# A decoder layer in fp32: the cross attention's weighted context rows as three fp32r passes

**Trace summary.** The page is one execution under the profiler, slowest core; times in us unless marked ns, Lnnn a source line. Parts: engine busy times, 40 slices in busy tenths (PEclk is TensorE's granted clock), DMA queues, the critical chain, the costliest instruction groups (busy, mean ns, idle before and its releaser), DMA issues.

```text
span 385.4 us, 9038 instructions
## 1 busy us (share of the span) xinstructions
PE 371.9 (97%) x3006; PEld 288.4 (75%) x3006; DVE 317.9 (82%) x776; ACT 256.6 (67%) x805; POOL 166.2 (43%) x181
## 2 busy tenths in 40 slices
PE   8889999999999999999999999999999999999975
PEld 7768778778877877787777887788787877677422
DVE  3988879968997799869997799869986998766995
ACT  3866676766767567756677666766776668725664
POOL 3574535543554345535553355535563534511000
PEclk9999999999999999999999999999999999999999
DMA  7400000001000100001000100000000000000003
GB/s 248 148 15 2 2 0 2 3 1 43 2 0 3 42 0 0 0 0 41 0 0 0 41 0 0 0 6 35 0 0 0 27 2 2 2 2 0 0 2 109
DMA packets 7191, 7.50 MB, mean 19 GB/s; under 512 B 1281, under 2 KB 5121, under 8 KB 7169
## 3 DMA queue, kind: packets, MB, share of 16 engines
q1 hardware_dynamic: 6736, 6.69, 5.6%
q10 hardware_dynamic: 432, 0.52, 0.4%
HBM read 6.16 MB, written 1.05 MB: 19 GB/s over the span
## 4 chain that ended last, share of the span: by engine, by line
PE 81%; DVE 8%; ACT 6%; issue 3%; POOL 1%; POOLq 0%; DVEq 0%; ACTq 0%
PE o_bank L497 15%; PE turned_bank L488 14%; PE score L478 14%; PE acc_bank L504 7%; PE side_bank L447 4%; ACT prob L759 4%; PE q_bank L447 3%; PE q_bank L449 3%; PE q_bank L448 3%; PE side_bank L555 3%; PE side_bank L448 3%; PE side_bank L449 3%; DVE h_max L1265 2%; PE side_bank L551 2%; PE score L609 2%
## 5 line engine op out<-in xcount | busy, mean ns | idle before, releaser
L1309 POOL TENSOR_TENSOR prob<-prob,rinv 128x512 f32<-128x512 f32 x128 | 133.6, 1045 | 165.3 <-DVE rinv L943 165.0
L759 ACT ACTIVATE prob<-score,negmax 128x256 f32<-128x256 f32 x252 | 117.2, 473 | 38.9 <-DVE negmax L939 37.2
L946 DVE COPY pT<-turned_bank 128x512 f32<-128x512 f32 x124 | 84.4, 681 | 22.3 <-PE turned_bank L488 20.7
L939 DVE TENSOR_REDUCE negmax<-score 128x2 f32<-128x512 f32 x126 | 85.8, 681 | 3.2 <-PE score L478 1.1
L488 PE MATMUL turned_bank<-ident,prob 128*128 128x128 f32 x496 | 76.8, 277 | 0.3 <-DVE pT L946 0.3
L497 PE MATMUL o_bank<-pT,v_sb 128*64 128x256 f32 x504 | 68.3, 392 | 0.0
L488 PEld LDWEIGHTS turned_bank<-ident,prob 128*128 128x128 f32 x496 | 56.5, 141 | 9.8 <-issue 1.0
L931 DVE TENSOR_TENSOR q_lo<-q_bank,q_hi 128x512 fp32r<-128x512 f32 x63 | 43.3, 689 | 12.0 <-ACT q_hi L750 10.3
L759 ACT ACTIVATION_READ_ACCUMULATOR prob<-score,negmax 128x1 f32 x252 | 51.4, 204 | 0.0
L478 PE MATMUL score<-q_hi 64*128 64x256 f32 x252 | 42.2, 329 | 3.3 <-ACT prob L759 2.7
L497 PEld LDWEIGHTS o_bank<-pT,v_sb 128*64 128x64 f32 x504 | 30.5, 136 | 19.6 <-issue 8.2
(11 more groups left out here) (242 smaller groups left out, 613.2 us busy)
## 6 DMA issues: line engine op xcount, KB each, us to landing
c_sb<-in_ctx_dram SPq DMA_DIRECT2D x8, 256.0 KB, 2.7
x_sb<-in_x_dram SPq DMA_DIRECT2D x8, 128.0 KB, 2.5
out_dram<-xn_all SPq DMA_DIRECT2D x4, 256.0 KB, 2.4
big<-in_L_attn_wk_dram ACTq DMA_DIRECT2D x2, 256.0 KB, 4.4
big<-in_L_attn_wq_dram SPq DMA_DIRECT2D x2, 256.0 KB, 4.9
big<-in_L_attn_wv_dram SPq DMA_DIRECT2D x2, 256.0 KB, 5.5
wo_sb<-in_L_attn_w_out_dram SPq DMA_DIRECT2D x1, 512.0 KB, 7.0
w_sb<-in_L_ffn_w_dram SPq DMA_DIRECT2D x2, 256.0 KB, 4.4
```

The lines of the kernel that those rows point to most:

```text
L759: last = nc.scalar.activation(prob[:, slot, t, :], banks[r][:, t * S:(t + 1) * S], ACT.Exp, bias=negmax[:, slot, t:t + 1], scale=1.0, accu ...
L939: nc.vector.tensor_reduce(negmax[:, slot], banks[r][:].rearrange("p (t k) -> p t k", k=S), X_AXIS, ALU.max, negate=True).then_inc(max_done, 1)
L946: nc.vector.tensor_copy(pT[:, slot].rearrange("p k q -> p (k q)"), bank[:]).then_inc(pT_done, 1)
L1309: nc.gpsimd.tensor_tensor(prob[:, slot], prob[:, slot], rinv[:, slot].unsqueeze(2).to_broadcast([P, QT, S]), ALU.mult).then_inc(prob_done, 1)
```

**Starting point.**

- time, median of 3 runs: 387.36 us (386.42 to 387.38)
- profiled execution's own time / its span: 387.24 us / 385.4 us
- PE (matmul) busy: 371.9 us, 97%
- DVE busy: 317.9 us, 82%
- ACT busy: 256.6 us, 67%
- POOL busy: 166.2 us, 43%
- chain that ended last: PE 81%, DVE 8%, ACT 6%, issue 3%, POOL 1%
- of it PE side_bank L555 (UX): 3%
- granted TensorE clock: 1.0 of full speed
- a middle batch: about 45 us

**Task.**

```python
def _L0_xattn_ref(k, v, q, Wk, Wv, bv, Wq, bq, Wo, bo):   # k = v = context, q = layernorm(x)
    kp = jnp.einsum('bsd,ed->bse', k, Wk)
    vp = jnp.einsum('bsd,ed->bse', v, Wv) + bv
    qp = jnp.einsum('bsd,ed->bse', q, Wq) + bq
    scores = jnp.einsum('bqd,bkd->bqk', qp, kp) * scale
    probs = jax.nn.softmax(scores, axis=-1)
    ctx = jnp.einsum('bqk,bkd->bqd', probs, vp)
    return jnp.einsum('bqd,ed->bqe', ctx, Wo) + bo
...
x = x + attention(layernorm(x)); x = x + cross(context, context, layernorm(x)); x = x + ffn(layernorm(x))
```

**Patch.** UX reads high and low halves in place of the fp32 tiles. ScalarE's copy of PX0 and PX1 out of PSUM now writes the high half (`x_pT_hi`), and VectorE subtracts it from the same bank to make `x_pT_lo`; `side_free` for these tasks now comes from VectorE. `x_rinv` is computed after the second subtraction. The context rows are split once per batch: ScalarE writes `c_rows_hi` at the end of step 1, GpSimd `c_rows_lo` in step 4 between its two scalings. UX issues twelve fp32r matmuls in place of four fp32 ones. The last batch's own cross attention is left as it was.

```diff
-PAIRED = ["TC", "TH", "TX", "QX", "XW"]
+PAIRED = ["TC", "TH", "TX", "QX", "XW", "PX0", "PX1"]
...
+        x_pT_hi = sb("x_pT_hi", [P, CT, QT, P], F32R)
+        x_pT_lo = sb("x_pT_lo", [P, CT, QT, P], F32R)
+        c_rows_hi = sb("c_rows_hi", [P, CT, D], F32R)
+        c_rows_lo = sb("c_rows_lo", [P, CT, D], F32R)
...  # TensorE, side()
                 elif task[:2] == "UX":
+                    pe.wait_ge(c_rows_lo_done, b)
+                    passes = ((c_rows_hi, x_pT_hi), (c_rows_lo, x_pT_hi), (c_rows_hi, x_pT_lo))
                     for kt in range(CT):
-                        last = nc.tensor.matmul(side_bank[:, 0:S], c_sb[:, p, kt, :],
-                                                x_pT[:, kt].rearrange("p t q -> p (t q)"),
-                                                start=(kt == 0), stop=(kt == CT - 1))
+                        for n, (rows, probs) in enumerate(passes):
+                            last = nc.tensor.matmul(side_bank[:, 0:S], rows[:, kt, :],
+                                                    probs[:, kt].rearrange("p t q -> p (t q)"),
+                                                    start=(kt == 0 and n == 0), stop=(kt == CT - 1 and n == 2))
...  # ScalarE, side()
                 elif task[:2] == "PX":
-                    copy(x_pT[:, :, int(task[2]), :], side_bank[:].rearrange("p (k q) -> p k q", q=P)
-                         ).then_inc(side_free, 1)
+                    copy(x_pT_hi[:, :, int(task[2]), :], side_bank[:].rearrange("p (k q) -> p k q", q=P)
+                         ).then_inc(side_hi, 1)
...  # ScalarE, end of step()
+                if kind != "first" and j == 1:
+
+                    copy(c_rows_hi[:], c_sb[:, 1 - parity]).then_inc(c_rows_hi_done, 1)
...  # VectorE, side(), among the tasks in PAIRED; it ends with last.then_inc(side_free, 1)
+                    elif task[:2] == "PX":
+                        t = int(task[2])
+                        last = subtract(x_pT_lo[:, :, t, :], side_bank[:].rearrange("p (k q) -> p k q", q=P),
+                                        x_pT_hi[:, :, t, :])
+                        if t == 1:
+                            nc.vector.reciprocal(x_rinv[:], x_rowsum[:]).then_inc(x_rinv_done, 1)
...
-                elif task == "PX1":
-                    dve.wait_ge(side_free, n)
-                    nc.vector.reciprocal(x_rinv[:], x_rowsum[:]).then_inc(x_rinv_done, 1)
...  # GpSimd
+            def context_lo(b, p):
+
+                pool.wait_ge(c_rows_hi_done, b)
+                nc.gpsimd.tensor_tensor(c_rows_lo[:], c_sb[:, p], c_rows_hi[:].bitcast(F32), ALU.subtract
+                                        ).then_inc(c_rows_lo_done, 1)
...  # GpSimd, step(), between the two scale_probs
+                if cross and j == 4:
+                    context_lo(b, 1 - parity)
```

More of the change, by code:

```diff
@@ L296, in decoder_layer @@
         side_hi = sem("side_hi")
+        c_rows_hi_done = sem("c_rows_hi_done")
+        c_rows_lo_done = sem("c_rows_lo_done")
         x_max_done = sem("x_max_done")
```

**Estimate beforehand.** The prediction took TensorE to bound the kernel where the change acts. From 387.4 us it took 2.0 us for six shorter UX and added 0.1 us for small pushes: 385.5 us, range 384.5 to 387.2 us.

**Effect.** New time over old: 0.9971, so close to no change.

| | before | after |
|---|---|---|
| time, median of 15 runs | 387.05 us (386.42 to 387.38) | 385.8 us (385.0 to 386.33) |
| profiled execution / its span | 387.24 / 385.4 us | 386.2 / 384.4 us |
| PE busy | 371.9 us | 370.2 us |
| DVE busy | 317.9 us | 325.8 us |
| ACT busy | 256.6 us | 259.6 us |

The ratio is 0.9971, with a 95% interval of 0.9964 to 0.9978: by the medians the change made the kernel 1.25 us faster, about 0.3%.

The account below looks back on a forecast made before the run.

Parts of the forecast that it names:

- The likeliest outcome named, faster by over 0.3%: Whole kernel: faster by over 0.3%, chance 0.66; within 0.3% had 0.27, slower by over 0.3% had 0.07.
- TensorE bounds the middle batches: Middle batches: the chain of waits is TensorE matmuls without a gap, and UX stands on it with 1.92 us.
- UX shrinks by 0.33 us, six times, 2.0 us: UX in six middle batches: twelve fp32r passes, 1.6 us with the switch, replace 1.92 us; 2.0 us saved in all.
- The seventh UX, in the tail, brings nothing: Tail: VectorE is held by GpSimd's root and its own normalisation, so nothing is counted for this UX.
- VectorE's fourteen subtractions vanish in its idle time: VectorE after each PX: a 0.69 us subtraction pushes the next pT copy some 0.4 us; 0.45 us idle absorbs it.
- 0.1 to 0.2 us for small pushes, ScalarE's context copy "into stretches with slack": ScalarE's context copy, about 0.6 us, and GpSimd's subtraction, about 1 us, meet slack; 0.1 to 0.2 us allowed overall.
- The way to 395 us, had the subtractions reached TensorE: First steps of a batch, VectorE nearly full: fourteen pushed copies reaching TensorE add 9.7 us against 2.0 won; no separate chance.

**Why the prediction was right, but for one of its terms.**

The prediction was 385.5 us, a fall of 1.9 us from 387.4; measured was 385.8, a fall of 1.25 us from 387.05. The time came out closer than the fall by luck: the value started from was 0.3 us above the later median of 15 runs, which hid about half of the 0.65 us by which the fall was overrated. The likeliest outcome named, faster by over 0.3%, is not certain either: the ratio of 0.9971 is 0.29%, with 0.22 to 0.36% as its interval. The main cause of the gain is what was forecast: the product of turned probabilities and context rows (UX) takes 1.63 us of TensorE's time in place of 1.92, in six middle batches where TensorE is never idle. The main cause of the shortfall is one ScalarE copy of 0.52 us in the last batch. The granted clock, 1.000 before and 0.998 after, is not a cause: a middle batch took 41.87 us at either reading.

- **TensorE bounds the middle batches.** Right. A middle batch fell from 42.15 to 41.87 us, which is what UX lost.
- **UX shrinks by 0.33 us, six times, 2.0 us.** Right in kind, a little too large: 0.29 us, six times, 1.7 us. Twelve passes of just under 0.12 us are 1.43 us, as reckoned, but the switch that follows the row-tiled scores (a head's scores use 64 of the array's 128 rows) costs 0.20 us ahead of fp32r passes, where 0.15 us had been read off the plain fp32 transposes. The Trainium skill, "TensorEngine Tiling (Array Packing)", Key Properties, says that changing the tiling mode drains TensorE. The trace agrees in that such a change costs time: 0.15 us ahead of transposes (0.59 against 0.44 for four) and 0.20 us ahead of fp32r passes (1.63 against 1.43). A plain fp32 product costs 0.44 us and an fp32r pass 0.12 us over 256 columns here, a ratio of 3.7. "FP8 and Floating Point Precision" of the Trainium skill, TensorE Precision Notes, has true FP32 as four passes; the measured ratio of 3.7 is near that. Three passes in place of 3.7 take about a fifth off, from 1.77 to 1.43 us for the four products, and the larger switch leaves 15% of UX, 1.92 to 1.63 us.
- **The seventh UX, in the tail, brings nothing.** Right. From the last step's output projection to the end of the span it is 44.5 us before and after; VectorE's wait of 0.82 us for GpSimd's root is unchanged.
- **VectorE's fourteen subtractions vanish in its idle time.** Right. With the subtractions left out, the middle and the last batch kept their length (41.87 and 45.26 us). With all splits but plain fp32 products, a middle batch took 42.14 us, as before the change. As forecast, the subtraction pushed the next pT copy (of turned self-attention probabilities) by just under half a microsecond, and the idle time before q_lo (the low half of the queries and keys) took that up. VectorE's idle time ahead of its copies of turned probabilities and of the low halves q_lo is 20.5 + 11.9 = 32.4 us without and 12.5 + 6.8 = 19.3 us with the subtractions.
- **0.1 to 0.2 us for small pushes, ScalarE's context copy "into stretches with slack".** This is the step that failed. The prediction saw the copy "close ahead of the next exponentials", but had no price for it there. In the middle batches it holds. In the last batch it does not: there ScalarE also scales the feed-forward weights (1.77 us) at the end of step 1, directly ahead of the exponentials that everything waits for, and the copy was put in front of them. It added 0.52 us to the chain. With that copy moved to the end of step 5, in the last batch alone, the same stretch fell from 45.27 to 44.75 us, and the kernel took 384.95 us; with the splits but no fp32r passes the last batch was 0.5 us longer than before the change. The Trainium skill, "ScalarE: Activation LUTs", What ACT_TABLE_LOAD costs, gives 186 ns and 0.833 ns an element for an ACTIVATE with immediates, and 93 ns of overlap between neighbours; for 512 elements an estimate from that page is 0.61 us alone and 0.52 us in a row, and the trace has 0.62 and 0.52.
- **The way to 395 us, had the subtractions reached TensorE.** Did not come about, though the margin in step 4 is narrow: with each subtraction made twice, a middle batch took 0.18 us more and the last one 0.45 us more, since TensorE then waits for the bank that the one in step 4 frees.

The sum from the traces: five batches 0.28 us shorter (-1.42), from the sixth UX to the last step 0.21 us longer (0.50 for the copy, less 0.29 for UX), rest and start-up 0.04 and 0.17 longer: -1.0 us, the difference of the spans, 385.4 and 384.4. Without the start-up it is -1.2 us, as the medians have it. The start-up, up to the first scores, ended at 11.02 to 12.23 us in the six traces taken, each of another kernel with the same work up to there.

**What to carry to other kernels.**

Check an added off-path instruction in every copy of the loop body that the kernel has, the peeled first and last ones above all: extra work that shares a slot there can put an otherwise idle engine on the chain. Turning fp32 products into three fp32r passes is worth about a fifth of their time here (1.77 to 1.43 us), less the switches around them, where TensorE is the limit and the splits find idle time; ask of each split not only whether its engine has time, but what it holds back until it is done, such as a PSUM bank. When the start of a kernel scatters by more than the effect, compare stretches between fixed landmarks of the traces, not only the total times.

**What the runs showed of the hardware that had not been expected.**

- The switch of TensorE from the row-tiled scores costs 0.20 us ahead of fp32r passes and 0.15 us ahead of fp32 transposes. The products of turned probabilities and values, tiled over columns, have the same behind them: the first of three like fp32r passes over 512 columns takes 0.43 us there, the next two 0.23 us. Between fp32 transposes and fp32r passes without a change of tiling there is none: the first pass takes 0.12 or 0.13 us like the others.
- Away from the start-up the traces are alike to a hundredth: a middle batch is 41.87 us in three different kernels, while the first scores start anywhere from 11.02 to 12.23 us. The difference is in the filler products ahead of the first data: the same 32 records took from 5.50 to 6.73 us. Why their pace differs was not found.
- GpSimd's subtraction of the context rows took 1.29 us and its scaling of probabilities 1.04 us, for the same 128 x 512 elements; neither stands in the chain of a middle batch. A subtraction on GpSimd of a tile from itself, also with an fp32r result, took 1.04 us, so neither the operation nor the type of the result makes the 1.29.
